# Another prologue for a two-block MetaFormer kernel: dummy products, first norm, binary setup and first scores rearranged

### Which function is being tuned?

```python
x = x + conv3x3_depthwise(_ln_c(x), sign(clip(w)))            # norm 1
t = tokens(x)
u = _ln_t(t)                                                   # norm 2
probs = softmax(u @ gate_w + gate_b); top 2 of 4, renormed     # "scores", "gates"
t = t + sum_e gate_e * (gelu(u @ w1[e] + b1[e], exact) @ w2[e] + b2[e])
x = x + window_ratio(_ln_c(t))                                 # box sums along width (5) and channels (20)
# W1, W2 binary by groups of rows: sign(W[g] - mean(W[g]))
h = quantize(_ln_t(x) @ sign(W1).T + b1); out = quantize(gelu(h) @ sign(W2).T + b2)
x = x + out
```

### What was edited?

- TensorE: 7 dummies instead of 9 ahead of the first transposes. `group_sums` moves behind the transposes of image 0, `group_means` behind those of the convolution; 4 dummies of 448 columns now come before `binary_signs`, 3 of 224 behind it, and 4 of 112 behind the transposes of u.
- Norm 1 of image 0 is applied by VectorE in two operations on the whole image instead of by ScalarE in seven.
- The scores of image 0 are computed by halves, with the first `hidden` product between them.
- ScalarE: a GELU of one column at the start; the copies of the gate and expert weights ahead of the sign functions; the first GELU ahead of the tanh of the gates.
- VectorE: the statistics of norm 1 of image 1 are taken while GpSimd has the power for norm 2 of image 0; `w1_low` pieces come later.
- Image 1 is loaded ahead of the 21 small loads of b2. The second half of u of image 0 goes to the bank aux[2].

```diff
@@ sync
+            step(-1, 2, -1, False)
             sp.wait_ge(b2_zeroed, 1)
...
-            run_steps(sp, step)
+            run_steps(sp, step, 0)
@@ tensor
-            def keep_warm(count):
+            def keep_warm(count, width=448):
...
+            def scores(slot, t0, t1):
+                gw = gws[:, :, :].rearrange("k s e -> k (s e)")
+                for t in range(t0, t1):
+                    cols = slice(t * TP, (t + 1) * TP)
+                    dst = aux[1][0:TP, t * 2 * EXPERTS:(t + 1) * 2 * EXPERTS]
+                    mm(dst, uh[slot][:, cols], gw, start=True, stop=False)
+                    last = mm(dst, ul[slot][:, cols], gw, start=False, stop=True)
+                return last
...
                 if not steady and n == -1:
-                    pe.wait_ge(groupsums_copied, 1)
-                    group_means()
+                    pe.wait_ge(rowsums_ready, 1)
+                    group_sums()
                     pe.wait_ge(diag_set, 1)
                     pe.wait_ge(xpad_ready, 2)
                     first_conv_products(0)
...
                     if not steady and n == -1:
+                        pe.wait_ge(groupsums_copied, 1)
+                        group_means()
+                        keep_warm(4)
                         binary_signs()
-                        keep_warm(4)
+                        keep_warm(3, 224)
...
+                if not steady and n == -1:
+                    keep_warm(4, 112)
+                    pe.wait_ge(u_rows_set, 2)
+                    pe.wait_ge(gws_set, 2)
+                    pe.wait_ge(uh_ready, 1)
+                    pe.wait_ge(ul_ready, 1)
+                    scores(sa, *HALF[0])
+                    pe.wait_ge(w1h_set, 1)
+                    pe.wait_ge(w1l_set, 1)
+                    pe.wait_ge(signs_copied, 1)
+                    hidden(0, sa)
+                    pe.wait_ge(uh_ready, 2)
+                    pe.wait_ge(ul_ready, 2)
+                    scores(sa, *HALF[1]).then_inc(score_ready, 1)
...
-                    for k in range(3):
+                    for k in range(1, 3):
                         hidden(k, sa)
...
             pe.wait_ge(warm_set, 1)
-            keep_warm(9)
+            keep_warm(7)
             pe.wait_ge(const_loaded, 16 * CONST_LOADS)
-            pe.wait_ge(rowsums_ready, 1)
-            group_sums()
@@ scalar
+                    act.wait_ge(w1_loaded, 16 * W1_LOADS)
+                    nc.scalar.copy(gws[:, 0, :], gw_raw[:, :]).then_inc(gws_set, 1)
+                    nc.scalar.copy(w1h[:, :, :], w1_raw[:, :, :]).then_inc(w1h_set, 1)
                     act.wait_ge(means_ready, 1)
...
+                if doing_a and not doing_m:
+                    gelu(0, a)
                 if doing_a:
                     act.wait_ge(gate_steps, GATE_DONE * a + GATE_X)
...
+            act.wait_ge(warm_set, 1)
+            nc.scalar.activation(first_gelu[:, :], warm[:, 0:1], ACT.Gelu)
             act.wait_ge(const_loaded, 16 * CONST_LOADS)
             nc.scalar.activation(taps[:, :], taps_raw[:, :], ACT.Sign).then_inc(tap_signs, 1)
-            step(-2, 1, -1, False)
@@ vector
-                    ln_stats(2, tok[sa], a)
+                    ln_rows(2, tok[sa])
+                    if not steady and n == -1:
+                        binary_means()
+                    ln_moments(2, a)
                     ln_centre(2, tok[sa], u, a)
...
                     if not steady and n == -1:
-                        w1_low(0)
+                        dve.wait_ge(x_loaded[sl], 16)
+                        ln_rows(1, tok[sl])
                     ln_apply(2, u, a)
                     if not steady and n == -1:
+                        w1_low(0)
...
                         w1_low(2)
-                        w1_low(3)
+                        ln_moments(1, n + 2)
...
-            step(-2, 1, -1, False)
+            dve.wait_ge(x_loaded[0], 16)
+            ln_stats(1, tok[0], 0, on_act=False)
+            ln_centre(1, tok[0], xn1, 0)
             dve.wait_ge(tap_signs, 1)
             for tap in range(FIRST_TAPS, TAPS):
...
+            ln_apply(1, xn1, 0)
             dve.wait_ge(fw_loaded, 16 * FW_LOADS)
```

More of the change, by code:

```diff
@@ L161, in metaformer @@
         warm = sb("warm", [TP, 448])
+        first_gelu = sb("first_gelu", [TP, 1])
         gw_raw = sb("gw_raw", [KROW, EXPERTS])
@@ L398, in out_images, with u_bank, run_steps @@
             return [(g - 3, 2) if j == 0 else (g - 2, j - 1)]
-        def run_steps(eng, step):
-            for n in range(-1, 3 * GROUP - 1):
+        def u_bank(n, steady):
+            return aux[2] if not steady and n == -1 else aux[1]
+        def run_steps(eng, step, first=-1):
+            for n in range(first, 3 * GROUP - 1):
                 step(n, n % GROUP, n // GROUP, False)
@@ L467, in _ @@
             mm = nc.tensor.matmul
-            def keep_warm(count):
+            def keep_warm(count, width=448):
                 for i in range(count):
-                    mm(yp[1][0:CH, 0:448], warm[:, 0:CH], warm[:, :], start=True, stop=True)
+                    mm(yp[1][0:CH, 0:width], warm[:, 0:CH], warm[:, 0:width], start=True, stop=True)
             def group_sums():
@@ L609, in chunks @@
                             last.then_inc(yp_ready, 1)
+                        if not steady and n == 0 and k + 3 == (EXPERTS - 1) * HCH:
+                            pe.wait_ge(w1l_set, EXPERTS)
                         if k + 3 < CHUNKS:
@@ L747, in step @@
                         pe.wait_ge(x3_steps, X3_DONE * b + X3_NUM)
-                    to_channels(u, 1, aux[1], uT_ready)
+                    to_channels(u, 1, u_bank(n, steady), uT_ready)
                 if is_last(n, steady):
@@ L764, in step @@
                 chunks(19, 20)
[L765 to L769, removed]
+                if not steady and n == -1:
[12 more added lines that the diff above has]
+                    scores(sa, *HALF[1]).then_inc(score_ready, 1)
+                elif doing_a:
                     pe.wait_ge(uh_ready, 2 * a + 2)
@@ L775, in step @@
                         gates_to_rows(n, 128)
[L776 to L782, removed]
+                    scores(sa, 0, TILES).then_inc(score_ready, 1)
                 if is_last(n, steady):
@@ L818, in step @@
                 if doing_a and not doing_m:
-                    pe.wait_ge(w1h_set, 1)
-                    pe.wait_ge(w1l_set, 1)
-                    pe.wait_ge(signs_copied, 1)
-                    for k in range(3):
+                    for k in range(1, 3):
                         hidden(k, sa)
-                    pe.wait_ge(w1l_set, EXPERTS)
+                    pe.wait_ge(w1l_set, EXPERTS - 1)
                     pe.wait_ge(loaded, 16 * WEIGHT_LOADS)
@@ L975, in step @@
                                          scale=kst[0:CH, C_M2:C_M2 + 1]).then_inc(signs_ready, 1)
-                    act.wait_ge(w1_loaded, 16 * W1_LOADS)
-                    nc.scalar.copy(gws[:, 0, :], gw_raw[:, :]).then_inc(gws_set, 1)
-                    nc.scalar.copy(w1h[:, :, :], w1_raw[:, :, :]).then_inc(w1h_set, 1)
                     act.wait_ge(signsT_ready, 1)
@@ L1045, in step @@
                 if doing_a:
-                    high(uh[sa], 1, aux[1], uT_ready, a, uh_ready)
+                    high(uh[sa], 1, u_bank(n, steady), uT_ready, a, uh_ready)
                 chunks(17, 19)
@@ L1071, in step @@
                 if doing_a and not doing_m:
-                    for k in range(3):
+                    for k in range(1, 3):
                         gelu(k, a)
-                if doing_l:
+                if doing_l and n >= -1:
                     for half in HALF:
@@ L1137, in _, with ln_rows, ln_moments @@
             v = nc.vector
-            def ln_stats(k, src, img, on_act=None):
-                c = Count(dve, ln[k], img * LN_VAR)
+            def ln_rows(k, src):
                 for t in range(TILES):
                     last = v.bn_stats(st[k][:, t, :], src[:, t, :])
-                c.done(last)
+                last.then_inc(ln[k], 1)
+            def ln_moments(k, img, on_act=None):
+                c = Count(dve, ln[k], img * LN_VAR)
+                c.n = 1
                 c.wait()
@@ L1158, in ln_stats @@
                 assert c.n == LN_VAR
+            def ln_stats(k, src, img, on_act=None):
+                ln_rows(k, src)
+                ln_moments(k, img, on_act)
             def ln_centre(k, src, dst, img):
@@ L1263, in add_expert, with binary_means @@
                                 ALU.add).then_inc(seg_added, 1)
+            def binary_means():
+                dve.wait_ge(group_means_ready, 1)
+                v.scalar_tensor_tensor(rowsum1[:, :], hp[2][:, 4:4 + HCH], -1.0 / (HID // GROUPS * CH), kst[:, C_M1:C_M1 + HCH],
+                                       ALU.mult, ALU.mult).then_inc(means_ready, 1)
             def copy_gates_rows(n, col):
@@ L1432, in step @@
                     low(ul[sa], uh[sa], 0, aux[0], uh_ready, a, ul_ready)
```

(17 more changed lines are left out.)

### What does the profiler show before the change?

The page is one execution under the profiler, slowest core; times in us unless marked ns, Lnnn a source line. Parts: engine busy times, 40 slices in busy tenths (PEclk is TensorE's granted clock), DMA queues, the critical chain, the costliest instruction groups (busy, mean ns, idle before and its releaser), DMA issues.

```text
span 800.0 us, 17787 instructions
## 1 busy us (share of the span) xinstructions
PE 766.1 (96%) x6341; PEld 724.8 (91%) x6341; DVE 682.6 (85%) x1801; ACT 546.2 (68%) x1432; POOL 183.8 (23%) x171
## 2 busy tenths in 40 slices
PE   9899999999999999999999999989999999999893
PEld 4699989999999999999899999979999999999793
DVE  6677888989899898898989889878998989874877
ACT  4467576776869596785959678585776949567661
POOL 3222131312131221312123122211412132140123
PEclk9799999999999999999999999999999999999987
DMA  7000000000000000000000010000100000000004
GB/s 151 1 1 1 2 16 2 16 2 16 2 17 1 17 1 2 16 1 17 16 16 17 1 31 2 17 18 2 31 2 16 17 16 17 1 16 2 10 7 107
DMA packets 29594, 12.93 MB, mean 16 GB/s; under 512 B 28892, under 2 KB 29373, under 8 KB 29502
## 3 DMA queue, kind: packets, MB, share of 16 engines
q1 hardware_dynamic: 29502, 11.74, 6.3%
HBM read 6.92 MB, written 4.82 MB: 15 GB/s over the span
## 4 chain that ended last, share of the span: by engine, by line
PE 56%; DVE 24%; ACT 11%; issue 5%; POOL 1%; DMA 1%; DVEq 0%; ACTq 0%; POOLq 0%
PE yp L605 18%; PE aux L571 6%; PE hp L519 5%; PE hp L520 5%; PE hp L521 5%; DVE conv L1181 4%; PE aux L532 4%; PE aux L526 4%; DVE ln_st L1142 3%; DVE den L1307 3%; ACT u L955 3%; ACT xn L955 3%; ACT h L886 2%; ACT part L897 2%; PE aux L510 2%
## 5 line engine op out<-in xcount | busy, mean ns | idle before, releaser
L605 PE MATMUL yp<-w2s,h 128*112 128x96 f32 x2688 | 324.1, 261 | 3.6 <-ACT h L886 2.3
L886 ACT ACTIVATE h<-hp 128x448 f32<-128x448 f32 (+1 forms) x384 | 193.2, 503 | 179.7 <-PE hp L521 176.2
L605 PEld LDWEIGHTS yp<-w2s,h 128*112 128x112 f32 x2688 | 304.9, 178 | 8.9 <-issue 2.7
L1595 POOL TENSOR_TENSOR ln_rstd<-ln_var,minus_half 112x7 f32<-112x7 f32 x63 | 112.2, 1782 | 423.0 <-DVE ln_var L1156 423.0
L519 PE MATMUL hp<-uh,w1h 97*128 97x448 f32 (+1 forms) x384 | 164.1, 427 | 0.0
L520 PE MATMUL hp<-ul,w1h 97*128 97x448 f32 (+1 forms) x384 | 131.8, 343 | 0.0
L521 PE MATMUL hp<-uh,w1l 97*128 97x448 f32 (+1 forms) x384 | 131.3, 342 | 0.0
L1181 DVE SCALAR_TENSOR_TENSOR conv<-xpad,taps,conv 96x784 f32<-96x784 f32 x124 | 127.6, 1029 | 3.3
L897 ACT ACTIVATE part<-yp,gates 112x96 f32<-112x96 f32 x448 | 117.0, 350 | 0.4 <-PE yp L605 0.4
L1262 DVE TENSOR_TENSOR tok<-tok,part 112x384 f32<-112x384 f32 (+1 forms) x128 | 67.5, 527 | 38.6 <-ACT part L897 34.1
L521 PEld LDWEIGHTS hp<-uh,w1l 97*128 97x128 f32 x384 | 72.6, 189 | 3.2
(11 more groups left out here) (194 smaller groups left out, 1209.1 us busy)
## 6 DMA issues: line engine op xcount, KB each, us to landing
tok<-in_x_dram SPq DMA_DIRECT2D x16, 294.0 KB, 3.1
out_dram<-y SPq DMA_DIRECT2D x12, 294.0 KB, 2.9
out_dram<-u SPq DMA_DIRECT2D x2, 294.0 KB, 3.3
w_raw<-in_L_ffn_w_dram SPq DMA_DIRECT2D x1, 576.0 KB
w2s<-in_L_ffn_w_dram SPq DMA_DIRECT2D x1, 576.0 KB, 6.4
kst<-in_const_dram SPq DMA_DIRECT2D x1, 531.0 KB, 4.5
b_raw<-in_L_ffn_b_dram SPq DMA_DIRECT2D x21, 1.5 KB
out_dram<-x SPq DMA_DIRECT2D x1, 294.0 KB, 2.9
```

The costliest lines, as they stand in the source:

```text
L605: last = mm(yp[seg % 2][0:TP, i * CH:(i + 1) * CH], hbuf[k % 4][:, i * TP:(i + 1) * TP], w2s[:, e, c, :], start=(c == 0 and i == 0), stop= ...
L886: nc.scalar.activation(hbuf[k % 4][:, 0:wd], hp[k % 3][:, 0:wd], ACT.Gelu).then_inc(gelu_done, 1)
L1595: gp.tensor_tensor(rstd[k][:, :], var[k][:, :], minus_half[:, :], ALU.pow).then_inc(rstd_ready[k], 1)
```

### How long did it take before?

| | |
|---|---|
| time, median of 3 runs | 803.2 us (801.46 to 804.27) |
| the profiled execution's own time | 801.75 us, span 800.0 us |
| granted clock of TensorE, mean | 0.984 |
| PE, busy share of the span | 96% |
| DVE / ACT / POOL | 85% / 68% / 23% |
| chain of waits: PE / DVE / ACT | 56% / 24% / 11% |

### Did it help?

Change in run time: -0.9%.

The changed kernel took 795.41 us (median of 4 runs, 795.27 to 795.87) against 802.33 us (801.35 to 804.27) for the kernel before: ratio 0.991, 95% interval 0.9891 to 0.9929. That is 6.9 us less; 6.0 had been forecast. The profiled execution took 795.5 us, span 793.7 us against 800.0 us. Mean granted clock 0.989 against 0.984, PE busy 763.1 us against 766.1 us.

A forecast was written before the change was run, and what follows sets the result against it. TensorE, busy nearly without a gap from about 30 us, was taken to carry an earlier start to the end: 1.8 + 4.6 + 0.5 - 0.9 = 6.0 us, so 803.2 - 6.0 = 797.2 us; range 794.5 to 801.0.

The forecast's parts named there:

- a lead won in the prologue reaches the end unchanged: From about 30 us TensorE is busy 96% of the span, so its earlier start reaches the end unless another engine eats it.
- The start: Ahead of image 0's first transposes: two dummies less and VectorE's norm let them begin near 9.1 us, 1.8 us gained.
- The clock's fall: TensorE's half clock from the 26 us slice into that at 36, 10.2 us; short dummies and halved scores expected to prevent it.
- 9.3 / 2 = 4.6 us: Clock term: about 9.3 busy us of TensorE at 1.2 GHz would run at 2.4 GHz, gaining 4.6 us.
- Small items, at most 0.5 us: First scores half a cast earlier, GELU's table load off the path, image 1 normed sooner: at most 0.5 us gained.
- The 0.9 us taken off: Deduction at image 1: VectorE's convolution then becomes the limit, so 0.9 us is subtracted from the gain.
- The strongest way to a slower kernel: Clock falls in the convolution's products or signs' wait: some 5 us lost against 2.3 gained, 806 us; slower given 0.04.

### Why was the prediction right, and which steps of it were wrong?

The change made the kernel 6.9 us faster (802.33 to 795.41 us, ratio 0.991, 0.9891 to 0.9929), where 6.0 us had been forecast. The main cause: image 1 enters the convolution 5.7 us earlier (33.54 instead of 39.28 us), and the lead is 5.7 us at 95 and at 738 us, read at the addition of GpSimd that ends the window ratio of each image. Of it 1.9 us come from an earlier start, and 3.8 us from the stretch between the transposes of u and image 1's convolution, where three limits of nearly equal height were taken away together: TensorE's half clock (26.4 to 36.7 us before), the GELU table load on ScalarE (1.28 us ahead of the first GELU), and VectorE's order of work (the statistics of norm 1 of image 1 ahead of the gates). The spans differ by 6.3 us: some 0.6 us arise behind 738 us, where the code is the same and the granted clock from 755 to 770 us was 0.77 before and 0.89 after.

- That a lead won in the prologue reaches the end unchanged was right for these two traces (5.7 us at 95 and at 738 us), but not as a rule. With two dummies put back at the start, the delay went from 1.9 to 4.2 us between those additions at 505 and 558 us, and with VectorE's order as before from 2.6 to 5.4 us; the clock between 510 and 530 us was 0.83 in both, 0.91 in the changed kernel.
- The start, forecast at 1.8 us, was right: the first transposes come 1.7 us earlier, those of u 1.9 us. With nine dummies instead of seven in the changed kernel everything up to 97 us came 1.9 us later.
- The clock's fall was rightly expected to go: granted clock 1.00 from 10 to 60 us of the profiled execution. Without the seven short dummies it fell at 27 us, after two idle stretches of 1.1 us each. The Trainium skill, TensorE: Matmul & The Clock Gate, under "What's actually happening", has activity release a throttle that is there by default; the traces agree, since the first dummies are spaced 0.75 us and the later ones 0.375 us.
- The step that failed is "9.3 / 2 = 4.6 us", the clock as a term of its own that one adds to the others. The kernel before with the dummies alone took 801.87 us, as before (ratio 1.0006, 0.9993 to 1.0019): the clock held up to 30.2 us instead of 26.4 us and the scores were done 1.2 us earlier, but VectorE reached the gates at 30.23 us as ever. There the clock fell and stayed at half until 37 us, up to where it had been at half before (36.7 us), and the table load kept the first GELU until 32.45 us. So the dummies neither held the clock by themselves nor earned anything where they held it. In the changed kernel its seven short dummies are worth 2.3 us in the trace (image 1's convolution at 35.85 instead of 33.54 us when they are left out).
- "Small items, at most 0.5 us" was too low by the same mistake seen from the other side. With the first GELUs as before, the way from the gates to image 1's convolution took 2.6 us more; with VectorE's order as before, GpSimd's first addition came 2.7 us later. The three single costs, 2.3, 2.6 and 2.7 us, sum to 7.6 us, twice the 3.8 us that they share, so they may not be added. They overlap for a reason that the traces show: each of the three opens a wait of TensorE (1.1, 1.6 and 1.8 us), and behind each the clock fell (at 27.0, 32.2 and 33.0 us). Up to the fall, the table load with its GELU cost 1.8 us and VectorE's order 1.1 us.
- The 0.9 us taken off because VectorE's convolution of image 1 would become the limit was not lost: from its start to TensorE's transposes of its result it is 11.35 us before and 11.38 us after, and TensorE waits for it 0.87 and 0.85 us. The errors, a clock term too large, small items too small, a deduction that wasn't due, nearly cancelled: that 6.0 us came so near to 6.9 is in part luck.
- The strongest way to a slower kernel, a fall of the clock already in the convolution's products, does happen, but costs less than the gain: in one execution of the unaltered changed kernel these took 7.17 instead of 5.48 us, the clock fell once more near 29.8 us, and it took 798.69 us.
- Open: how often the clock falls in the changed kernel. Its eight runs lie between 795.27 and 798.69 us, and only two of them have a trace in which this could be seen. The six with a mean granted clock of 0.989 to 0.991 took 795.27 to 795.87 us, those with 0.988 and 0.986 took 796.49 and 798.69 us. Image 1 loaded ahead of b2, the scores by halves and the moved binary setup were not tried by themselves, and each limit put back has one trace.

### What carries over to other kernels?

When several engines wait for each other in a prologue, take the gain of one repair only up to the next chain: write down when each of the others would be ready if that repair were in, and forecast the earliest mark that all of them allow, not a sum of terms. Here dummy products paid only together with the repairs on the other engines, so close the gaps first (a table loaded early, statistics moved into a wait) and lay the dummies over what is left. And measure a prologue by a mark at the loop's entry: medians here spread over 3 to 9 us, and a lead can change later in the program (in three of the eight traces 1.2 to 2.8 us were lost between 505 and 560 us).

### What did the runs show of the hardware?

- The first rise of the clock is not at the same time in each execution: dummies of the same code change their spacing from 0.75 to 0.375 us between 5.06 and 7.45 us, which moves the end of nine of them by up to 0.7 us (10.65 and 11.37 us). PEclk is given as 1.00 all the while, so at the very start it is the spacing that tells the clock. Weight loads of the dummies in the changed kernel's timeline:

```profile
4.50 0.28 PEld L479 LDWEIGHTS yp<-warm 112*96 112x96 f32 x1 [0.46 <-issue]
5.24 0.22 PEld L479 LDWEIGHTS yp<-warm 112*96 112x96 f32 x1 [0.46 <-issue]
5.68 0.16 PEld L479 LDWEIGHTS yp<-warm 112*96 112x96 f32 x1 [0.21 <-issue]
```

- The clock can fall under load. In the slowest execution of the changed kernel it went to 1.2 GHz at 29.8 us, though TensorE's only idle stretch from 20 us on was one of 0.31 us. In the kernel before with added dummies it fell at 30.2 us, with idle stretches of 0.29 and 0.34 us from 20 us on. In both, dummies of 112 columns and the scores' products of 8 columns had run just before. Two other traces of the changed prologue (as it is, and with nine dummies at the start) have these products in the same order and no fall there, so what decides it stays open.
- A switch of ScalarE's table cost 1.3 us: before, tanh ends at 31.08 us, the load runs from 31.09 for 1.28 us, and the GELU starts at 32.39 us. The Trainium skill, ScalarE: Activation LUTs, in its section on what a table load costs, has the load at about 1283 ns, as here, and a drain that makes it 2.66 us; no drain shows in this trace, and the measurement decides. With a GELU as the first function of the program, the later sign, tanh and GELU functions all ran on that one table: the changed kernel has one load in all, the kernel before has two.
